# Value bias through a row-sum column, the keys' low part on GpSimd, the mask on ScalarE, and two of three banks of turned probabilities split by one operation

## The diff under test

- Value bias: the values are stored as sum times rstd without the bias. Row 77 of the last key tile of the values holds the bias, the exponential's row sum is accumulated into column S of buf, and the last turn takes 78 columns, so that the attention product adds sum x bias. The separate multiply-add per value tile goes; ScalarE's copy and VectorE's low part each take rstd as a factor, and the zero test of the mask compares with the negated bias after an added multiplication.
- Keys: ScalarE first adds the bias into Kf and then copies it rounded (two operations for one); the low part is a GpSimd subtraction in place of a VectorE one.
- The mask on the inverse sum moves from VectorE to ScalarE, behind the exponential of the next tile.
- Turned probabilities: bank T0 is split as before; T1 and T2 are copied by one ScalarE operation of 768 columns and subtracted by one VectorE operation.
- In the prologue some text products and pieces are reordered.

```diff
@@ -142,7 +142,7 @@
         V0 = sb("V0", [P, 2, NT, D], F32R, ph)
         K0 = sb("K0", [KR, 2, SE], F32R, ph)
         Q = sb("Q", [KR, 2, 4, CW], F32R, ph)
-        buf = sb("buf", [P, 3, S], F32, ph)
+        buf = sb("buf", [P, 3, S + 1], F32, ph)
 
         pl = ExitStack()
         XP_hi = sb("XP_hi", [P, DH, NIMG], F32R, pl)
...
@@ -828,6 +832,12 @@
                 pool.tensor_tensor(Kf[RB:KR, 0:w], stat[RB:KR, at], r_at(b)[RB:KR, at], ALU.mult).then_inc(k_stat, 1)
                 pool.wait_ge(k_stat, m + 1)
 
+            def low_k(b, c):
+                w = images(c) * P
+                pool.wait_ge(k_hi, b * NC + c + 1)
+                pool.tensor_tensor(k_at(1, b, c * CW, w), Kf[:, 0:w], k_at(0, b, c * CW, w).bitcast(F32), ALU.subtract
+                                   ).then_inc(k_lo, 1)
+
             def scaled_pairs(t):
                 b, i = t // NT, t % NT
...
@@ -883,21 +893,24 @@
 
             pool.wait_ge(ld_rows, 16 * 6)
             pool.tensor_scalar(br_row[:], br_row[:], -1.0, None, ALU.mult).then_inc(su_pool, 1)
+            pool.tensor_scalar(nb2[:], v_bias[:, D:D + 2], -1.0, None, ALU.mult).then_inc(su_pool, 1)
             pool.wait_ge(su_pool, POOL_STEP["c_sel"] + 3)
             for c in range(NC):
                 ln1(0, c)
                 static_k(0, c)
                 if c == 1:
+                    low_k(0, c)
                     add_bo(0, c)
                     for part in range(2):
                         first_pairs(0, part)
                         first_pairs(1, part)
                 elif c == 2:
                     first_pairs(0, c)
-                    pool.wait_ge(k_lo, c + 1)
+                    low_k(0, c)
                     first_pairs(1, c)
                     add_bo(0, c)
                 else:
+                    low_k(0, c)
                     add_bo(0, c)
             pool.wait_ge(pp_a, PIECES)
             pool.memset(K1[:, :, S:SE].bitcast(F32), 0.0).then_inc(k_pad, 1)
@@ -913,6 +926,8 @@
                     static_k(b + 1, c)
                 if more:
                     scaled_pairs(t + 3)
+                if has_next:
+                    low_k(b + 1, c)
                 if t:
                     token_sum(t - 1)
                 ln2(b, c, 0)
...
@@ -986,8 +1001,26 @@
 
             def split_v(b, c, j):
                 i = img_index(b, c, j)
-                act.wait_ge(v_f, i + 1)
-                act.activation(v_at(0, b, c * TC + j, P), vf[:, j, 0:D], ACT.Copy).then_inc(v_hi, 1)
+                T = c * TC + j
+                act.wait_ge(v_sum, i + 1)
+                act.wait_ge(rs1_done, b * NC + c + 1)
+                act.activation(v_at(0, b, T, P), vf[:, j, 0:D], ACT.Copy, scale=rs1[:, T:T + 1]).then_inc(v_hi, 1)
+
+            def bias_row(b):
+
+                act.activation(v_at(0, b, NT - 1, P)[RB:P], v_bias[RB:P, 0:D], ACT.Copy).then_inc(su_act, 1)
+
+            def mask_sum(b, c, j):
+                t = b * NT + c * TC + j
+                r = nrows(c, j)
+                at = (b % 2) * NIT + c * TC + j
+                if r == P:
+                    act.wait_ge(m_done, b * NC + c + 1)
+                elif b == 0:
+                    act.wait_ge(mk_out, 48)
+                act.wait_ge(rinv_done, t + 1)
+                act.activation(smax[0:r, j, 3:4], smax[0:r, j, 2:3], ACT.Copy,
+                               scale=maskt[0:r, b:b + 1] if r < P else mask[:, at:at + 1]).then_inc(rs_done, 1)
 
             def stage(b, c):
                 n = images(c) * P
...
@@ -1003,7 +1036,9 @@
                 w = images(c) * P
                 act.wait_ge(k_mul, b * NC + c + 1)
                 act.wait_ge(k_stat, b * NC + c + 1)
-                act.activation(k_at(0, b, c * CW, w), Kf[:, 0:w], ACT.Identity, bias=kb[0:KR]).then_inc(k_hi, 1)
+                act.activation(Kf[:, 0:w], Kf[:, 0:w], ACT.Identity, bias=kb[0:KR]).then_inc(k_sum, 1)
+                act.wait_ge(k_sum, b * NC + c + 1)
+                act.activation(k_at(0, b, c * CW, w), Kf[:, 0:w], ACT.Copy).then_inc(k_hi, 1)
 
             def high_q(b, c, bank):
                 m = b * NC + c
@@ -1021,7 +1056,7 @@
                 r = nrows(c, j)
                 act.wait_ge(max_done, t + 1)
                 act.activation(buf[0:r, t % 3, 0:S], buf[0:r, t % 3, 0:S], ACT.Exp,
-                               bias=smax[0:r, j, 0:1], scale=-1.0, accum_out=smax[0:r, j, 1:2]).then_inc(exp_done, 1)
+                               bias=smax[0:r, j, 0:1], scale=-1.0, accum_out=buf[0:r, t % 3, S:S + 1]).then_inc(exp_done, 1)
 
             def scaled_x2(t):
...
@@ -1181,6 +1216,7 @@
             stage(0, 1)
             for j in range(TC):
                 split_v(0, 0, j)
+            bias_row(0)
             txt_piece(18)
             copy_VP(4, 6)
             copy_VP(5, 7)
...
@@ -1193,15 +1229,15 @@
             high_q(0, 1, 4)
             high_k(0, 1)
             high_tv(0)
-            txt_piece(22)
             high_tv(1)
-            txt_piece(23)
             stage(0, 2)
             for j in range(TC):
                 split_v(0, 1, j)
+            txt_piece(22)
+            txt_piece(23)
+            copy_rstd(0, 2, 5)
             high_tv(2)
             high_tv(3)
-            copy_rstd(0, 2, 5)
             high_tv(4)
             high_q(0, 2, 5)
             high_k(0, 2)
@@ -1217,10 +1253,10 @@
                 t = b * NT + c * TC
                 more = has_next or c < NC - 1
                 for j in range(TC):
-                    for u in range(NC):
-                        act.wait_ge(t_ready, NC * (t + j) + u + 1)
-                        act.activation(PT_hi[:, TC * u:TC * (u + 1), :].rearrange("p a b -> p (a b)"),
-                                       ps[:, TB[u], 0:CW], ACT.Copy).then_inc(t_hi, 1)
+                    for lo, n in ((0, 1), (1, NC - 1)):
+                        act.wait_ge(t_ready, NC * (t + j) + lo + n)
+                        act.activation(PT_hi[:, TC * lo:TC * (lo + n), :].rearrange("p (u a) b -> p u (a b)", u=n),
+                                       ps[:, T0 + lo:T0 + lo + n, 0:CW], ACT.Copy).then_inc(t_hi, n)
                     if j == 0:
                         if has_next:
                             stage(b + 1, c)
@@ -1230,6 +1266,9 @@
                         exp_tile(b, c, j + 1)
                     elif more:
                         exp_tile(*nxt(b, c), 0)
+                    mask_sum(b, c, j)
+                    if b == 0 and c == 0 and j == 0:
+                        bias_row(1)
                     if j == 1 and has_next:
                         high_q(b + 1, c, T1)
...
@@ -1444,15 +1483,10 @@
                 w = images(c) * P
                 dve.wait_ge(k_ready, m + 1)
                 dve.wait_ge(r_done, m + 1)
+                if m:
+                    dve.wait_ge(k_lo, m)
                 dve.tensor_tensor(Kf[0:RB, 0:w], ps[0:RB, bank, 0:w], r_at(b)[0:RB, c * CW:c * CW + w], ALU.mult
                                   ).then_inc(k_mul, 1)
-
-            def low_k(b, c):
-                w = images(c) * P
-                dve.wait_ge(k_hi, b * NC + c + 1)
-                dve.scalar_tensor_tensor(out=k_at(1, b, c * CW, w), in0=Kf[:, 0:w], scalar=kb[0:KR],
-                                         in1=k_at(0, b, c * CW, w).bitcast(F32), op0=ALU.add, op1=ALU.subtract
-                                         ).then_inc(k_lo, 1)
 
             def low_q(b, c, bank):
                 m = b * NC + c
@@ -1471,27 +1505,35 @@
                     dve.wait_ge(vp_done, i + 1)
                 dve.wait_ge(v_ready, i + 1)
                 dve.tensor_tensor(vf[:, j, :], ps[:, bank, 0:VW], VP[:, c * TC + j, :], ALU.add).then_inc(v_sum, 1)
-                dve.wait_ge(v_sum, i + 1)
-                dve.wait_ge(rs1_done, b * NC + c + 1)
-                dve.scalar_tensor_tensor(out=vf[:, j, :], in0=vf[:, j, :], scalar=rs1[:, c * TC + j:c * TC + j + 1],
-                                         in1=v_bias[:], op0=ALU.mult, op1=ALU.add).then_inc(v_f, 1)
 
             def chunk_mask(b, c):
                 m = b * NC + c
                 n = images(c)
                 at = (b % 2) * NIT + c * TC
-                dve.wait_ge(v_f, img_index(b, c, 0) + n)
+                dve.wait_ge(v_sum, img_index(b, c, 0) + n)
+                dve.wait_ge(rs1_done, m + 1)
                 if m:
                     dve.wait_ge(m_done, m)
-                dve.tensor_scalar(qk[:, 0:n, :], vf[:, 0:n, D:D + 2], 0.0, None, ALU.not_equal).then_inc(m_qk, 1)
+                dve.tensor_tensor(qk[:, 0:n, :], vf[:, 0:n, D:D + 2],
+                                  rs1[:, c * TC:c * TC + n].unsqueeze(2).to_broadcast([P, n, 2]), ALU.mult).then_inc(v_f, 1)
+                dve.wait_ge(v_f, m + 1)
+                dve.tensor_tensor(qk[:, 0:n, :], qk[:, 0:n, :], nb2[:].unsqueeze(1).to_broadcast([P, n, 2]), ALU.not_equal
+                                  ).then_inc(m_qk, 1)
                 dve.wait_ge(m_qk, m + 1)
```

(97 more changed lines are left out.)

## The program it belongs to

```python
q = src @ Wq.T + bq                      # src: layer norm of the tokens
k = src @ Wk.T + bk
v = src @ Wv.T + bv
row_mask = (q[:, :, 0] != 0) & (k[:, :, 0] != 0)
scores = jnp.where(row_mask[:, :, None], q @ k.T / 16, -1e9)
prob = jnp.where(row_mask[:, :, None], softmax(scores), 0.0)
h = h + (prob @ v) @ Wo.T + bo
# then h = layer_norm(h + experts(layer_norm(h)))
```

## The kernel as it stood

| | |
|---|---|
| time, median of 3 | 1116.43 us (1116.01 to 1118.82) |
| profiled execution | 1116.27 us, span 1114.5 us, mean granted TensorE clock 0.989 |
| TensorE matmul, weight load busy | 1047.7 us (94%), 1005.0 us (90%) |
| VectorE, ScalarE, GpSimd busy | 902.2 us (81%), 602.2 us (54%), 635.9 us (57%) |
| chain that ended last | TensorE 67%, VectorE 20%, issue 6%, DMA 3%, ScalarE 2% |
| copy of a bank, ScalarE (PT_hi, 384 columns) | 489 ns, 216 times |
| subtraction of a bank, VectorE (PT_lo, 384 columns) | 544 ns, 216 times |
| value sum, VectorE (128 x 258, PSUM and SBUF) | 419 ns |

### One profiled run, no edit

The page is one execution under the profiler, slowest core; times in us unless marked ns, Lnnn a source line. Parts: engine busy times, 40 slices in busy tenths (PEclk is TensorE's granted clock), DMA queues, the critical chain, the costliest instruction groups (busy, mean ns, idle before and its releaser), DMA issues.

```text
span 1114.5 us, 21426 instructions
## 1 busy us (share of the span) xinstructions
PE 1047.7 (94%) x7576; PEld 1005.0 (90%) x7576; DVE 902.2 (81%) x2029; ACT 602.2 (54%) x1227; POOL 635.9 (57%) x896
## 2 busy tenths in 40 slices
PE   6999789999999999999999887999999999999998
PEld 5889688998988989898898886999999999999997
DVE  3545889898989989899899654988889888888885
ACT  3344345545554545454554445757676676766752
POOL 1342367777777777777777652744445445453541
PEclk9999899999999999999999998999999999999999
DMA  6235242222222222223223213303032230303000
GB/s 192 114 116 167 75 121 84 63 85 82 68 80 82 68 79 82 71 76 85 79 65 85 82 34 95 100 17 111 27 101 72 56 110 29 102 29 103 24 28 27
DMA packets 72750, 88.18 MB, mean 79 GB/s; under 512 B 29732, under 2 KB 57076, under 8 KB 72644
## 3 DMA queue, kind: packets, MB, share of 16 engines
q1 hardware_dynamic: 71012, 86.29, 25.3%
q10 hardware_dynamic: 1632, 0.53, 0.2%
HBM read 65.69 MB, written 21.11 MB: 78 GB/s over the span
## 4 chain that ended last, share of the span: by engine, by line
PE 67%; DVE 20%; issue 6%; DMA 3%; ACT 2%; POOL 1%; SPq 1%; DVEq 0%; ACTq 0%; POOLq 0%
PE ps L1906 25%; PE ps L2448 18%; PE ps L1992 15%; PE ps L1899 4%; DVE PT_lo L1705 3%; DVE vf L1476 2%; DVE buf L1506 2%; DVE Z L1532 2%; DVE vf L1473 2%; DVE st L1539 2%; DVE V L1493 1%; PE ps L1925 1%; DMA w_raw<-in_L_ffn_W 1%; PE ps L1940 1%; DMA mt<-mk 1%
## 5 line engine op out<-in xcount | busy, mean ns | idle before, releaser
L1992 PE MATMUL ps<-V,PT_hi 128*128 128x256 f32 (+1 forms) x1296 | 242.3, 287 | 20.7 <-DVE PT_lo L1705 11.6
L1992 PEld LDWEIGHTS ps<-V,PT_hi 128*128 128x128 f32 (+1 forms) x1296 | 197.1, 185 | 27.2 <-DVE PT_lo L1705 11.7
L1023 ACT ACTIVATE buf<-buf,smax 128x1101 f32<-128x1101 f32 (+1 forms) x72 | 87.7, 1218 | 177.7 <-DVE smax L1506 176.5
L1992 PE MATMUL ps<-V,PT_lo 128*128 128x256 f32 (+3 forms) x648 | 182.7, 282 | 0.0
L2448 PE MATMUL ps<-w_hi,h_hi 128*128 128x256 f32 (+1 forms) x576 | 166.2, 289 | 1.8 <-DVE h_lo L1778 1.5
L838 POOL TENSOR_TENSOR buf<-buf,R 128x1024 f32<-128x1024 f32 (+1 forms) x70 | 158.1, 2259 | 9.2 <-DMA buf<-pp 7.6
L2448 PE MATMUL ps<-w_hi,h_lo 128*128 128x256 f32 (+1 forms) x576 | 161.7, 281 | 0.0
L2448 PE MATMUL ps<-w_lo,h_hi 128*128 128x256 f32 (+1 forms) x576 | 161.3, 280 | 0.0
L1309 ACT ACTIVATE gel<-ps,b_sb 128x384 f32<-128x384 f32 (+1 forms) x192 | 106.3, 553 | 101.0 <-PE ps L1906 82.4
L1778 DVE TENSOR_TENSOR h_lo<-gel,h_hi 128x384 fp32r<-128x384 f32 (+1 forms) x192 | 122.6, 682 | 26.9 <-ACT h_hi L1312 26.7
L969 POOL TENSOR_SCALAR ve<-mv 128x1 f32<-128x1 f32 (+1 forms) x72 | 22.3, 309 | 210.0 <-DVE mv L1791 210.0
(11 more groups left out here) (330 smaller groups left out, 2544.8 us busy)
## 6 DMA issues: line engine op xcount, KB each, us to landing
buf<-pp SPq DMA_DIRECT2D x64, 512.0 KB, 3.3
w_raw<-in_L_ffn_W SPq DMA_DIRECT2D x31, 512.0 KB, 6.1
out<-yb SPq DMA_DIRECT2D x64, 128.0 KB, 1.7
pp<-Z SPq DMA_DIRECT2D x12, 512.0 KB, 2.6
pp<-Z SPq DMA_DIRECT2D x8, 308.0 KB, 3.9
buf<-pp SPq DMA_DIRECT2D x64, 38.5 KB, 3.3
buf<-pp SPq DMA_DIRECT2D x8, 308.0 KB
b_raw<-in_L_ffn_b SPq DMA_DIRECT2D x16, 128.0 KB, 6.1
```

The costliest lines, as they stand in the source:

```text
L1023: act.activation(buf[0:r, t % 3, 0:S], buf[0:r, t % 3, 0:S], ACT.Exp, bias=smax[0:r, j, 0:1], scale=-1.0, accum_out=smax[0:r, j, 1:2]).the ...
L1992: m = pe.matmul(ps[0:r, OB, 0:D], PT[0:kr, kt, 0:r], v_at(lo, b, kt, kr), start=(n == 0), stop=(n == 3 * NT - 1))
```

## Expected

The attention stage was taken as bound by TensorE's work plus 30.7 us of waits for VectorE; VectorE's net 3 us less per chunk exceeded the 1.6 us gap, half to two thirds closing gave 16 us: 1100 us, range 1090 to 1112.

## Measured

Faster: a run takes 1.1% less time than it did.

The changed kernel takes 1104.26 us (median of 4, 1102.52 to 1106.55) against 1116.86 us (median of 4) before: ratio 0.9886, interval 0.9859 to 0.9913, 12.6 us less. The profiled execution was one of the longer ones, 1105.96 us.

A forecast was written before the change was run, and what follows sets the result against it.

The forecast's parts named there:

- What bounds the stage: Attention stage: time is TensorE's own work, unchanged, plus its gaps waiting for VectorE, 30.7 us between 160 and 590 us, the gain's ceiling.
- The size: Attention stage: half to two thirds of TensorE's gaps close, since the join keeps some, giving a gain of 16 us.
- The step that failed: VectorE per three-tile chunk: 4.3 us leaves; net roughly 3 us less of about 23, more than the 1.6 us gap.
- The keys' low part: VectorE, per chunk of three tiles: its removal was counted as 1.2 us of the 4.3 us that leaves.
- The mask's worth: VectorE, mask on the sum: its removal was counted as 3 x 0.202 us per chunk of three tiles.
- The join of two banks: Turned probabilities' second and third bank: saves 0.4 us fixed VectorE time a chunk, adds perhaps 0.7 us idling for ScalarE's copy.
- The cost that comes back with the bias: VectorE, per chunk: one more small mask operation and a dearer low part of the values, about 0.7 us.
- The prologue, nothing either way: Prologue: its reordering was claimed to be worth nothing, neither gain nor loss.
- The way to the other side: Between turn and attention product: join and GpSimd work lose 0.4 us per tile, 29 against 22 us, 1123 us; slower: 0.09.

## Afterwards

### Why the prediction was right in its range, and which of its terms were off

The main cause: the multiply-adds of the value bias, three a chunk, stood on VectorE where TensorE waits for what comes next, and they are gone. The first stood right ahead of the last tile's low part; the other two stood behind it, ahead of the values' low part and the output sum. In the kernel before they made 5.4% of the chain that ended last between 150 and 640 us. With this part alone (and the prologue's order) the kernel took 1099.07 us against 1117.0 before, ratio 0.9835; with the other three parts and without this one it took 1120.89 against 1116.84. One unused operation of the same size per chunk, put back at the place of the first, took the changed kernel from 1104.3 to 1114.8 us, and TensorE's wait for the low part from 6.1 to 15.2 us. The same operation in the middle tile, where VectorE waits 1.54 us for TensorE, left it at 1104.6. The other two were not tested one by one.

- What bounds the stage: TensorE's own work plus its waits for VectorE. Right. TensorE's busy time hardly moved (1047.7 to 1045.3 us), the span fell by 10.3 us in the profiled executions, and the weight loads' waits for the low part and for the output sum fell from 30.7 to 16.8 us between 160 and 590 us.
- The size: 16 us forecast, 12.6 us measured, 1104.3 inside the range of 1090 to 1112. The forecast rested on half to two thirds of the waits closing. They did close by nearly half, but the sum behind it weighed the parts wrongly, and that the number came so near is in part luck: the bias alone gave 17.9 us, more than was forecast for all four parts, and the join took 6.5 us back. The last sequence gave back 2.4 us more, at a granted clock of 0.96 against 1.00 between 600 and 640 us, which the forecast did not have.
- The step that failed: the terms were added up by VectorE time per chunk, wherever they stood (3 us less, more than the 1.6 us of waits). Where it was tested, time counted only where TensorE waited for what stood behind it. The keys' low part, 1.2 us of the sum, was worth nothing that can be measured: with it back on VectorE the kernel took 1105.8 us. It stood in front of a wait: in one chunk of the kernel before it ended at 311.56 us, and TensorE's product, for which the output sum behind it waits, at 311.59. The mask's worth stays open (1108.2 us with it back on VectorE, intervals overlapping), but keys and mask together cannot be worth much: without the join the kernel took 1097.8 us with both moved and 1099.1 with neither.
- The join of two banks: it was entered as a saving of 0.4 us of fixed time and a loss of perhaps 0.7 us of idling per chunk, 0.3 us net. The fixed part was right (2 x 544 - 952 = 136 ns a tile). With the banks apart the kernel took 1097.8 us, so the join costs 6.5 us, 0.31 us in each of 21 chunks, and the attention product's wait for the output sum is longer by the same 6.5 us (16.4 against 9.9). In the middle tile the delay reaches TensorE: the joined copy ends later, the subtraction waits 0.55 us for it, the extreme and the output sum follow in VectorE's order, and the attention product of that tile waits for the output sum of the one before. From the turn to that product it is 4.85 us with the join, 4.51 us without. So the size of the term was about right, but in the forecast's sum most of it vanished, as 3 us less was more than the waits anyway; it came off the gain in full.
- The cost that comes back with the bias, put at 0.7 us a chunk: the mask's operations take 1.21 us a chunk of three (885, 166 and 162 ns) against 0.61 before, and three low parts of the values 88 ns more each (569 against 481 ns over the stage), 0.87 us in all. About right.
- The prologue, nothing either way: a small cost rather than nothing. In the seven traced kernels with this prologue the first output sum starts 1.0 to 2.8 us later than before; in the two with the keys' low part on VectorE, 5.2 and 5.6 us.
- The way to the other side, 0.4 us lost in each of 72 tiles: the mechanism is real, but the loss shows in the one tile of three in which the attention product waits for the output sum.

### What to carry to other kernels

When an engine in a chain of engines has many small operations, price each by the wait that follows it and not by its duration: put one unused operation of that size at the candidate place, and the time it costs is an estimate of what removing the real one can give (here 10 us for one of three a chunk, where removing all three gave 17.9). Time in front of a wait for another engine is free only up to the length of that wait: one operation in the gap cost nothing, the second and third together 20 us. Joining two operations to save a fixed part also delays the first result; where a second engine pipelines with the first bank by bank, compare the saved fixed part (136 ns here) with the lost overlap (0.34 us at the place where TensorE waits).

### What the runs showed of the hardware that was not expected

In these traces a VectorE operation that reads two operands from SBUF took far longer than its size when a large GpSimd operation was running. The six-column multiplication of the changed kernel, from its timeline, with the GpSimd operation beside it:

```profile
314.87 2.01 POOL L848 TENSOR_TENSOR buf<-buf,R 128x1024 f32<-128x1024 f32 x1
...
315.93 0.97 DVE L1517 TENSOR_TENSOR qk<-vf,rs 128x6 f32<-128x6 f32 x1
```

It ends at 316.90, GpSimd's operation at 316.88 us. With the keys' low part back on VectorE, the same multiplication took 308 ns in the mean instead of 885. The unused multiply-add in the gap did the same:

```profile
307.14 2.44 POOL L848 TENSOR_TENSOR buf<-buf,R 128x1024 f32<-128x1024 f32 x1
...
308.86 1.00 DVE L1514 SCALAR_TENSOR_TENSOR vf<-VP,half_neg,v_bias 128x258 f32<-128x258 f32 x1
```

GpSimd's ends at 309.58, VectorE's 0.28 us behind it; with no large GpSimd operation running at its start, the same one took 0.48 us in the other place. The Trainium skill, page "SBUF — State Buffer", section "SBUF: two separate sides", says that the two engines share a port pair as an exclusive lock, which a VectorE operation with two SBUF inputs and a GpSimd operation that reads SBUF take for the whole instruction, the other being blocked. The first trace agrees, 0.02 us between the two ends. The second is near it, but 0.28 us behind GpSimd's end is less than the 0.48 us that the operation takes by itself, so it was not held for all of the time. It is one reason to count such an operation, when it is moved, by its neighbours on GpSimd and not by its old duration: the multiply-adds of this size took 705 ns in the mean in the kernel before and 982 ns in the middle tile, three a chunk.
